# Differential attention with scores on two 62-row halves of the array, exponentials of 2048 and 1024 columns in turn, and keys and queries laid out through DRAM

## The edit

Scores: the rows of an item are laid out as two tiles of 62 rows, each with two half heads, at partitions 0 and 64. A pair is two chunks of keys against 512 queries, in four matmuls of 256 columns, two on each half of the array, into a slot of two banks as before. Exponentials: of the three slots the first two are taken in one instruction of 2048 columns, the third in one of 1024. The probabilities lie in a ring of six pairs. The order on TensorE stays: scores of the pair three ahead, and after every second pair a quad. Layout: the three parts of the keys are stored to DRAM as they come, the masked queries are stored to DRAM in three stores, and the rows of both are loaded from there. Loops over batches are unrolled, several semaphores become one, and the weights of the last mixture lie where they can be loaded before the stage ends. The diff, cut to its core:

```diff
-        PAIRS_QK = ((0, 0), (0, 1), (0, 2), (1, 0), (1, 1), (2, 0))
-        KROWS = 16 * len(PAIRS_QK)
-        ROWS = KROWS + 12
-        RING_LOADS = 16 * len(PAIRS_QK)
+        TILES = 2
+        HT = 4 // TILES
+        TROW = P // TILES
+        TDIM = 4 * HT
+        SET1, SET3, SHIFT, SET2, TROWS = 0, 24, 32, 38, 62
+        RING_LOADS = 16 * 3 * TILES
         SCALE1 = 0.5
-        UNIT = 2
-        NBUF = 3
-
-
-        UNITS = []
-        for g in range(HG):
-            UNITS.append([(c, UNIT) for c in range(0, KC, UNIT)])
-            if g % 4 == 3:
-                UNITS[g][-1:] = [(KC - 2, 1), (KC - 1, 1)]
-        UNIT0 = [sum(len(u) for u in UNITS[:g]) for g in range(HG + 1)]
-        NU = UNIT0[HG]
+        PAIRS_K = KC // 2
+        NPAIR = ITEMS * PAIRS_K
+        SLOTS_S = 3
+        RING_P = 6
+        PAIR = 2 * BANK
+        EXPS = []
+        while sum(n for _, n in EXPS) < NPAIR:
+            first = sum(n for _, n in EXPS)
+            EXPS.append((first, 2 if first % SLOTS_S == 0 and first + 1 < NPAIR else 1))
+        EXP_OF = [i for i, (_, n) in enumerate(EXPS) for _ in range(n)]
...
-        probs_d = (wide[:, 0:4096], weights[:, 0:4096])
+        probs_d = wide[:, 4096:4096 + RING_P * PAIR]
         k_square = wide[:, 0:4096].bitcast(BF16)
-        q_rows = wide[:, 4096:12288].bitcast(BF16)
-
-        acc_sb = wide[:, 12288:13312].rearrange("p (i c) -> p i c", i=2)
-        heads_d = wide[:, 13312:14464].rearrange("p (i v) -> p i v", v=VCOLS)
-        q_parts = wide[:, 14464:15232].bitcast(BF16).rearrange("p (i c) -> p i c", i=3)
-        shift_parts = wide[:, 15232:15424].bitcast(BF16).rearrange("p (i g c) -> p i g c", i=ITEMS, g=3)
+        q_rows = weights[:, 0:4096].bitcast(BF16)
+        q_cols = HT * S
...
-        q_masked = work[:, 4096:7168].bitcast(BF16).rearrange("p (i b j c) -> p i b j c", i=3, b=B, j=4)
+        q_masked = work[:, 4096:5632].bitcast(BF16).rearrange("p (i b j c) -> p i b j c", i=3, b=B, j=HT)
+        k_dram = nc.dram_tensor("k_dram", [P, 3, NCHUNK * P], BF16).ap()
+        q1_dram = nc.dram_tensor("q1_dram", [P, 3, B * HT * S], BF16).ap()
+        q2_dram = nc.dram_tensor("q2_dram", [P, 3, B * HT * S], BF16).ap()
+        q3_dram = nc.dram_tensor("q3_dram", [P, B * HT * S], BF16).ap()
...
+            def store_keys(b):
+                for n in range(GB * b, GB * (b + 1)):
+                    sp.wait_ge(k_third, n + 1)
+                    sp.dma_start(k_dram[:, :, n * BANK:(n + 1) * BANK], k_parts[:, :, n * BANK:(n + 1) * BANK])\
+                      .then_inc(k_stored, 16)
...
+                if b >= 1:
+                    store_keys(b - 1)
...
-            sp.wait_ge(k_third, GROUPS)
+            store_keys(B - 1)
...
-                for r, (_, part) in enumerate(PAIRS_QK):
-                    sp.dma_start(key_ring[16 * r:16 * (r + 1), g % SLOTS, :],
-                                 k_parts[16 * g:16 * (g + 1), part, bass.ds(b * KEYS, KEYS)])\
-                      .then_inc(loaded[g % SLOTS], 16)
+                keys = slice(b * KEYS, (b + 1) * KEYS) if isinstance(b, int) else bass.ds(b * KEYS, KEYS)
+                for i in range(TILES):
+                    at, dim = TROW * i, TDIM * (TILES * g + i)
+                    sp.dma_start(key_ring[at + SET1:at + SET1 + 3 * TDIM, g % SLOTS, :],
+                                 k_dram_r[3 * dim:3 * (dim + TDIM), keys]).then_inc(loaded[g % SLOTS], 16)
+                    sp.dma_start(key_ring[at + SET3:at + SET3 + TDIM, g % SLOTS, :],
+                                 k_dram[dim:dim + TDIM, 0, keys]).then_inc(loaded[g % SLOTS], 16)
+                    sp.dma_start(key_ring[at + SET2:at + SET2 + 3 * TDIM, g % SLOTS, :],
+                                 k_dram_r[3 * dim:3 * (dim + TDIM), keys]).then_inc(loaded[g % SLOTS], 16)
 
 
             sp.wait_ge(x_done, 2 * B)
+            sp.wait_ge(k_stored, 16 * GROUPS)
             for g in range(SLOTS):
                 load_keys(0, g, ring_loaded)
 
+            for i, dst in enumerate((q1_dram, q2_dram, q3_dram)):
+                sp.wait_ge(q_masked_ready, HT * (i + 1))
+                src = q_masked[:, i, :, :, :].rearrange("p b j c -> p (b j c)")
+                if i < 2:
+                    src = src.unsqueeze(1).to_broadcast([P, 3, B * HT * S])
+                sp.dma_start(dst, src).then_inc(q_stored[i], 16)
...
-                for r, (part, _) in enumerate(PAIRS_QK):
-                    if g == 0:
-                        sp.wait_ge(q_masked_ready, 4 * (part + 1))
-                    dst = q_rows[16 * r:16 * (r + 1), :].rearrange("p (b g c) -> p b g c", b=B, g=HG)[:, :, g, :]
-                    src = q_masked[16 * g:16 * (g + 1), part, :, :, :].rearrange("p b j c -> p b (j c)")
-                    sp.dma_start(dst, src).then_inc(q_rows_loaded[g % SLOTS], 16)
+                cols = slice(g * B * q_cols, (g + 1) * B * q_cols)
+                for i in range(TILES):
+                    at, dim = TROW * i, TDIM * (TILES * g + i)
+                    if g == 0 and i == 0:
+                        sp.wait_ge(q_stored[0], 16)
+                    sp.dma_start(q_rows[at + SET1:at + SET1 + 3 * TDIM, cols], q1_dram_r[3 * dim:3 * (dim + TDIM), :])\
+                      .then_inc(q_rows_loaded[g], 16)
...
-            with act.Fori(0, B) as b:
-                for g in range(HG):
-                    for k, (c, n) in enumerate(UNITS[g]):
-                        u = UNIT0[g] + k
-                        act.wait_ge(scores_mm, b * NU + (u + 1))
-                        if c % 4 == 0:
-
-                            act.wait_ge(pv_done, b * (HG * QUADS) + (QUADS * (g + 1) + c // 4 + 1))
-                        bank = UNIT * (u % NBUF)
-                        half = probs_d[c // 8]
-                        nc.scalar.activation(half[:, (c % 8) * BANK:(c % 8 + n) * BANK],
-                                             ps[:, bank:bank + n, :].rearrange("p k c -> p (k c)"),
-                                             ACT.Exp, scale=SCALE1).then_inc(exp_done, 1)
...
-            nc.vector.memset(wide[KROWS:ROWS, 8192:12288], 0.0).then_inc(q_rows_zero, 1)
 
             def mask_queries(i):
-                for j in range(4):
+                for j in range(HT):
...
-            def score_unit(b, u):
-
-                g = max(i for i in range(HG) if UNIT0[i] <= u)
-                c, n = UNITS[g][u - UNIT0[g]]
-                if c == 0:
-
-                    pe.wait_ge(q_rows_loaded[g % SLOTS], (g // SLOTS + 1) * RING_LOADS)
-                    pe.wait_ge(ring_loaded[g % SLOTS], (b * (HG // SLOTS) + (g // SLOTS + 1)) * RING_LOADS)
-                pe.wait_ge(exp_done, b * NU + (u + 1))
-                for i in range(n):
-                    mm = nc.tensor.matmul(ps[:, UNIT * (u % NBUF) + i, :],
-                                          key_ring[0:ROWS, g % SLOTS, (c + i) * P:(c + i + 1) * P],
-                                          q_rows[0:ROWS, bass.ds(b * (HG * BANK) + g * BANK, BANK)],
-                                          start=True, stop=True)
+            def score_pair(q):
+
+                i, k = divmod(q, PAIRS_K)
+                b, g = divmod(i, HG)
+                if k == 0:
+
+                    pe.wait_ge(q_rows_loaded[g], RING_LOADS)
+                    pe.wait_ge(ring_loaded[g % SLOTS], (i // SLOTS + 1) * RING_LOADS)
+                if q >= SLOTS_S:
+                    pe.wait_ge(exp_done, EXP_OF[q - SLOTS_S] + 1)
+                col = (g * B + b) * q_cols
+                for c in range(2):
+                    for j in range(TILES):
+                        rows = slice(TROW * j, TROW * j + TROWS)
+                        mm = nc.tensor.matmul(ps[:, 2 * (q % SLOTS_S) + j, c * q_cols:(c + 1) * q_cols],
+                                              key_ring[rows, g % SLOTS, (2 * k + c) * P:(2 * k + c + 1) * P],
+                                              q_rows[rows, col:col + q_cols], start=True, stop=True)
                 mm.then_inc(scores_mm, 1)
...
-            def weigh_quad(b, g, w, u):
-
-                if w == 0:
-                    pe.wait_ge(acc_added, b * (HG * 4) + 4 * (g + 1))
-                    if g % GI == 1:
-                        pe.wait_ge(folded, b * (HG // GI) + (g // GI + 1))
-                    pe.wait_ge(staged, b * HG + (g + 1))
-                pe.wait_ge(exp_done, b * NU + (u + 1 + NBUF))
+            def weigh_quad(w):
+
+                i, k = divmod(w, QUADS)
+                if k == 0:
+                    if i >= 2:
+                        pe.wait_ge(acc_added, 4 * (i - 1))
+                    if i % GI == 1 and i > GI:
+                        pe.wait_ge(folded, i // GI)
+                    pe.wait_ge(staged, i + 1)
+                pe.wait_ge(exp_done, EXP_OF[2 * w + 1] + 1)
                 for n in range(4):
-                    c = 4 * w + n
-                    mm = nc.tensor.matmul(ps[32 * n:32 * (n + 1), 6 + g % 2, :], v_stage[:, g % 2, c, :],
```

(208 more changed lines are left out.)

66 lines of the change are left out of this document (21 added, 45 removed).

## The computation

```python
# L1_xattn: encoder_feature = ctx_1024 (b, 2048, 128), decoder_feature = layernorm(x) (b, 128, 128)
HEADS = 16; dh = 8; half = 4                       # 32 half heads of 4 dimensions
q = decoder_feature @ Wq.T                         # (b, t, 128) -> (b, 32, t, 4)
k = encoder_feature @ Wk.T                         # (b, n, 128) -> (b, 32, n, 4)
v = encoder_feature @ Wv.T                         # (b, n, 128) -> (b, 16, n, 8)
scale = 1.0 / jnp.sqrt(jnp.float32(half))
att = jax.nn.softmax(jnp.einsum('bhtd,bhnd->bhtn', q, k) * scale, axis=-1)
att = att.reshape(b, HEADS, 2, t, n)
att = att[:, :, 0] - lam * att[:, :, 1]
out = jnp.einsum('bhtn,bhnd->bhtd', att, v)
```

## The kernel as it stood

| | |
|---|---|
| time, median of 3 runs | 610.3 us (608.02 to 614.28) |
| span of the profiled execution | 608.5 us |
| TensorE busy | 529.4 us (87%) |
| ScalarE busy | 371.5 us (61%) |
| VectorE busy | 266.2 us (44%) |
| mean granted TensorE clock | 0.952 |
| chain that ended last, largest parts | TensorE weighing 21%, TensorE scores 21% |

### Profiler output for the unedited kernel

How to read it: one execution, slowest core, us unless ns; L and a number is a source line. 1 busy time by engine, 2 the same in 40 slices (tenths; PEclk the granted TensorE clock), 3 DMA queues, 4 the chain that set the end, 5 groups by cost and what they waited for, 6 DMA issues and landing times.

```text
span 608.5 us, 8889 instructions
## 1 busy us (share of the span) xinstructions
PE 529.4 (87%) x3058; PEld 234.7 (39%) x3058; DVE 266.2 (44%) x535; ACT 371.5 (61%) x574; POOL 69.9 (11%) x92
## 2 busy tenths in 40 slices
PE   6988897987765996389999999999999999777887
PEld 2566665436652455022222222222222222245435
DVE  4325433366536267703333433333334333563862
ACT  1447444245771420179999999999999999243320
POOL 3135324000006002000000000000000000000100
PEclk8799999999996899579999999999999999899899
DMA  7044241000215000255532333322223340800000
GB/s 238 20 132 139 93 81 36 0 0 2 92 48 92 13 0 1 39 94 93 96 52 49 53 52 52 52 43 48 43 47 52 53 102 17 107 4 1 1 0 18
DMA packets 32201, 32.78 MB, mean 54 GB/s; under 512 B 14124, under 2 KB 25896, under 8 KB 31656
## 3 DMA queue, kind: packets, MB, share of 16 engines
q1 hardware_dynamic: 32168, 32.34, 26.4%
HBM read 16.33 MB, written 0.26 MB: 27 GB/s over the span
## 4 chain that ended last, share of the span: by engine, by line
PE 51%; DVE 5%; issue 1%; ACT 1%; PEldq 1%; POOL 0%; POOLq 0%; DVEq 0%; ACTq 0%
PE ps L1500 21%; PE ps L1484 21%; PE ps L1603 3%; PE ps L1631 2%; PE ps L1509 1%; PE ps L451 1%; DVE xn L413 1%; PEldq L1440 1%; PE ps L1579 1%; DVE work L974 1%; DVE wide L970 1%; PE ps L1584 1%; DVE wide L1043 0%; POOL rstd L431 0%; DVE stats L402 0%
## 5 line engine op out<-in xcount | busy, mean ns | idle before, releaser
L739 ACT ACTIVATE wide<-ps 128x1024 f32<-128x1024 f32 x128 | 126.3, 1028 | 24.0 <-PE ps L1484 22.9
L1484 PE MATMUL ps<-wide,work 108*128 (+1 forms) x512 | 134.6, 386 | 5.7 <-PEq L1469 5.7
L739 ACT ACTIVATE weights<-ps 128x1024 f32<-128x1024 f32 (+1 forms) x136 | 125.8, 983 | 1.5 <-PE ps L1484 0.3
L1484 PEld LDWEIGHTS ps<-wide,work 108*128 108x128 bf16 x512 | 40.6, 99 | 137.6 <-ACT wide L739 52.7
L1040 DVE COPY wide<-ps 32x512 f32<-32x512 f32 x32 | 21.8, 681 | 140.7 <-PE ps L1500 140.1
L1500 PE MATMUL ps<-wide,work 128*32 128x512 f32 x512 | 68.3, 606 | 0.0
L1500 PE MATMUL ps<-weights,work 128*32 128x512 f32 x512 | 68.2, 605 | 0.0
L1043 DVE TENSOR_TENSOR wide<-wide,ps 32x512 f32<-32x512 f32 x96 | 65.8, 686 | 3.3
L611 POOL COPY work<-v 128x256 f32 x32 | 13.6, 427 | 249.8 <-PE ps L1500 233.2
L442 ACT COPY xn_t<-ps 128x512 f32<-128x512 f32 x6 | 3.5, 587 | 56.5 <-PE ps L437 56.5
L451 PE MATMUL ps<-ident_h 128*128 128x512 bf16 x127 | 31.9, 409 | 2.5 <-POOL ident_h L570 1.9
(11 more groups left out here) (238 smaller groups left out, 694.5 us busy)
## 6 DMA issues: line engine op xcount, KB each, us to landing
work<-k_parts SPq DMA_DIRECT2D x192, 64.0 KB, 2.3
work<-in_mask_BxS_ik SPq DMA_DIRECT2D x4, 1024.0 KB, 5.0
wide<-work SPq DMA_DIRECT2D x48, 64.0 KB, 2.5
wide<-in_L_ffn_w SPq DMA_DIRECT2D x1, 1024.0 KB, 5.7
weights<-in_L_ffn_W_gate_up SPq DMA_DIRECT2D x2, 512.0 KB, 5.7
weights<-in_L_attn_WO SPq DMA_DIRECT2D x2, 256.0 KB, 4.6
work<-in_L_attn_W SPq DMA_DIRECT2D x2, 256.0 KB, 3.0
weights<-in_L_ffn_W_down SPq DMA_DIRECT2D x1, 512.0 KB, 4.0
```

The lines of the kernel that those rows point to most:

```text
L739: nc.scalar.activation(half[:, (c % 8) * BANK:(c % 8 + n) * BANK], ps[:, bank:bank + n, :].rearrange("p k c -> p (k c)"), ACT.Exp, scale=S ...
L1484: mm = nc.tensor.matmul(ps[:, UNIT * (u % NBUF) + i, :], key_ring[0:ROWS, g % SLOTS, (c + i) * P:(c + i + 1) * P], q_rows[0:ROWS, bass.ds( ...
```

## On the chip

Run time went up by 4.3%.

The changed kernel takes 637.31 us (median of 4 runs, 636.49 to 638.4) where the kernel before, run beside it, takes 611.41 us: a ratio of 1.0434, 95% interval 1.0384 to 1.0484. It is slower by about 26 us. The profiled executions have spans of 608.5 us before and 636.6 us after, a difference of 28.1 us.

A forecast was written before the change was run, and what follows sets the result against it. It took TensorE and ScalarE as both nearly full in the attention stage, with TensorE's kept order then making ScalarE stand. Stage +18 us, folds -4, queries +1 and context load +1 gave 624 us, 601 to 650 in 8 cases of 10.

The forecast's parts named there:

- The stage's mechanism: Attention stage: TensorE's kept order makes ScalarE stand 0.9 us every six pairs, 6.5 us a round instead of 5.9.
- the handover from engine to engine: Attention stage, between doubles: about 0.4 us of handover and weight loading within 1.9 us.
- the two halves of the array would run at once: Scores on TensorE: a pair falls from 0.49 to about 0.25 us; if the halves don't run at once, over 650 us.
- The stage's total: Attention stage, 256 pairs: 277 us against some 259 us before, some 18 us more.
- TensorE's slack would hide about half of the folds: Attention stage: slack on TensorE hides about half of the folds, -4 us.
- Ahead of the stage: Before attention: memset and half the masking leave VectorE; queries through DRAM about +1 us net, context load about +1 us.
- The context load: Next batch's load stands behind key stores; last key part ends 59.86 us, context wanted 66.26; about +1 us over the batches.
- the 3.2 us one that left VectorE: Ahead of the stage: a 3.2 us memset leaves VectorE, along with half of the masking.
- The queries: Ahead of the stage: queries now pass through DRAM, put at +1 us net.
- The premise on ScalarE: Exponentials: 0.19 us is fixed, 2048 columns take about 1.8 us; ScalarE alone would need 5.6 us for six pairs.

## Review

### Why the prediction had the direction right and the size too small

**Main cause, shown.** The changed kernel is slower because one exponential of 2048 columns (a double) frees two pairs of score banks at once, while TensorE's program puts a quad of weighing between the scores of those two pairs. ScalarE then stands 0.89 us in every six pairs. With the quad moved behind both pairs and nothing else changed, the time fell from 637.31 to 602.46 us, below the 611.97 us of the kernel before in the same runs. A ring of nine probability pairs instead of six changed nothing (638.78 us).

**Where the size was lost.** The prediction added 14 us in the attention stage and 2 us ahead of it, 16 us in all. (That gives its 624 us from the span of the profiled execution, 608.5 us; from the time, 610.3 us, it would be 626.) The span grew by 28.1 us: 18.2 in the stage, 7.1 ahead of it and 2.8 behind it.

**The stage's mechanism, right.** The prediction said that ScalarE would stand 0.9 us every six pairs, and that a round of six pairs would take 6.5 us instead of 5.9. The trace shows 0.89 us and 6.37 us. From the end of one double to the start of the next, with a single exponential between them, it counted 1.9 us, 0.4 us of it for the handover from engine to engine; it was 1.80 us. It also said that the two halves of the array would run at once: two pairs of scores took 0.54 us instead of 0.97. The Trainium skill, TensorEngine Tiling (Array Packing), Key Properties, says that tiles can load weights and multiply in parallel; by these numbers the trace agrees.

**The stage's total, a step that failed.** The prediction set 277 us, which is 6.5 us for each of 42.7 rounds and nothing else, against 259 us, which is the whole stage of the kernel before with its folds (the additions of the four column tiles into the heads); the rounds alone were 42.7 x 5.9, some 252 us. So its 18 us were a difference of unlike things, and the 4 us that it took off for folds came from a sum that held none. Its own terms, like against like, give 26 us for the rounds and, less 4, some 22 for the stage. Measured, the rounds grew by 20 us (6.37 instead of 5.9 us) and the stage by 18.2 us, from 260.3 to 278.5 us. That TensorE's slack would hide about half of the folds was right. Here is one stretch of 96 units or pairs (16 rounds, three folds) in each kernel, first the kernel before (chain of waits, from 300.60 to 397.66 us), then the changed one (ScalarE's timeline, from 309.76 to 413.24 us):

```profile
300.60 0.97 PE ps L1484 x4
...
397.66 0.97 PE ps L1484 x4
```

```profile
309.76 4.56 ACT L761 ACTIVATE wide<-ps 128x2048 f32<-128x2048 f32 x3 [0.89 <-PE ps L1512]
...
413.24 4.56 ACT L761 ACTIVATE wide<-ps 128x2048 f32<-128x2048 f32 x3 [0.89 <-PE ps L1512]
```

These are 97.06 and 103.48 us, where 16 rounds alone take 94.3 and 101.9. A fold added 0.91 us before and 0.52 us after. That the stage missed by only 4 us is in part luck: a round sized 0.13 us too long made up for most of the wrong base.

**Ahead of the stage, the step that failed most.** The prediction put +1 us on the context load behind the key stores and +1 us net on the queries' way through DRAM, +2 us in all. The first scores came 7.1 us later, although the changed kernel's execution had begun at a higher TensorE clock, which gave it about 2.5 us (last section); at an equal start it would have been some 9.6 us, an estimate from these two numbers. Three terms were mis-sized or left out:

- The context load. The prediction compared the end of the last key part (59.86 us) with the time at which the context is wanted (66.26 us), which leaves 6.4 us, but did not set against it what the load and the issues ahead of it take. Batch 2's load was issued at 41.37 us, where the kernel before issued it at 33.49; its transposes ran 6.7 us later, at 48.06 us, and TensorE stood 5.19 us. The warming matmuls (dummy work that the kernel issues to keep TensorE busy) behind this part came 4.3 us later, and 6.9 us later in another execution of the same instructions up to there, whose clock had begun as low as that of the kernel before. With the stores issued one batch later the kernel took 631.78 us, 5.5 us less.
- GpSimd's memsets of the ring's rows of ones. They were cut from one of 12 rows into two of 6, and took 13.93 us instead of 6.92: the time went with the columns, not with the rows. VectorE's layer norm beside them went from 8.19 to 14.16 us, and the hidden layer behind it started 6.0 us later. Of memsets, the prediction spoke only of the 3.2 us one that left VectorE. With the rows of ones written as f32, half as many columns, the norm took 7.34 us and the kernel 631.91 us, 5.4 us less. The Trainium skill, SBUF — State Buffer, Who interferes with whom, says that VectorE in its two-port modes and GpSimd take turns at one pair of ports, and that the later one stands until the other has ended. The trace agrees in that the norm lasted as long as the memsets (14.16 us beside 13.93, 7.34 beside 7.10), while the same four VectorE instructions took 1.26 us with no memset beside them; which mode VectorE was in it does not show.
- The queries. Here the prediction was too dark. From the first part of the queries to the first scores it took 12.47 us instead of 12.85, and from the start of the norm ahead, now without a memset beside it, to the first part of the queries 3.3 us less than before.

**Behind the stage, left out.** From the last weighing to the end of the span it took 2.8 us more, of which the trace shows 1.1 us in the first twenty warming matmuls (6.83 us instead of 5.74) and 0.6 us in the last fold (1.77 instead of 1.14). The granted clock was 0.74 from 547 to 560 us, where it had been 0.89 from 517 to 532 us before. In the profiled executions of the five variants of the changed kernel this part took 87.5 to 90.4 us, in the changed kernel 89.4, in the kernel before 86.6. This was read from the traces and not tested; the cause stays open.

**The premise on ScalarE.** The prediction read 0.19 us of fixed cost from 1.03 us for 1024 columns against 0.61 us for 512, and from it about 1.8 us for 2048 columns and 5.6 us for six pairs with doubles, against 5.9. By its own numbers 2048 columns come to 1.87 us, and the trace has 1.88. But the 5.9 us was TensorE's pace: from 300 to 500 us of the kernel before, TensorE was busy all the time and ScalarE for 189 of the 200 us. With singles alone behind the cheaper scores the kernel took 598.69 us and ScalarE needed 0.916 us a pair; with doubles and the quad put behind it needed 0.905. More than half of the fixed part lies under the exponential before it: a double, a single, a double and a single back to back took 5.48 us, where their durations add up to 5.82, so 0.11 us of overlap at each of three joins. The Trainium skill, ScalarE: Activation LUTs, What ACT_TABLE_LOAD costs, gives 186 ns plus 0.833 ns a column, and 93 ns of overlap between neighbours. That is 1039 and 1892 ns as an estimate by the page, where the trace has 1028 and 1880; the overlap of 0.11 us is a little more than the page's. So the gain that the runs show is that of the cheaper scores, and the doubles brought none: with the quad put behind, the kernel with doubles took 602.46 us, with singles 598.69. No run had the scores on two halves without the new layout through DRAM, so what each of these gives by itself is not shown.

### What to carry to other kernels

Before an instruction is widened so that it frees two buffers at once, go through the program of the engine that refills them and put nothing long between the two refills. A fixed cost read from the durations of two sizes can be much more than what fewer instructions save, as it was here: look whether neighbours overlap, and which engine sets the pace. When a transfer or a memset is moved or cut in two, price what stands behind it in its queue and what runs beside it.

### What the runs showed of the hardware that was not expected

- A GpSimd memset of 6 rows took as long as one of 12: 13.93 us for two of 6 x 8192 bf16, 6.92 us for one of 12 x 8192. As 6 x 4096 f32, half as many columns of the same bytes, two took 7.10 us.
- The granted clock from 14 to 24 us was 0.50, the lower of TensorE's two levels, in the execution of the kernel before and 0.80 in that of the changed kernel, although the work there is the same and TensorE had been busy for 6.45 of the 8 us from 10 to 18 us in both; the eight matmuls of the first scores of the cross attention took 6.23 us and 3.70 us, which gave the changed kernel about 2.5 us. The views by windows, first before, then after (the clock is the third number from the end):

```profile
14.00:24.00 10.00, 8.91 (x22) 5.19 (x23) 1.68 (x2) 2.35 (x4) 0.00 (x0) 0.50 0.19 53
```

```profile
14.00:24.00 10.00, 9.05 (x35) 5.85 (x36) 1.54 (x2) 3.18 (x6) 0.00 (x0) 0.80 0.20 55
```

  It is not the change: with the rows of ones written as f32, which differs from the changed kernel only much later, this clock was 0.51, the same matmuls took 6.15 us, and the warming matmuls behind the context started at 112.64 us instead of 109.98. Why one execution begins low and another high stays unexplained.
